# Graph attention with Winograd-form products: in the last row block the scores of C11, C21 and C22 stand together behind the first tile of the seventh product

### Which function is being tuned?

```python
# x: (128, 64, 1024) f32, adj: (128, 64, 64) int, weight, wq, wk: (1024, 1024)
output = jnp.einsum('bni,io->bno', x, weight)
q = jnp.einsum('bni,io->bno', x, wq)
k = jnp.einsum('bni,io->bno', x, wk)
alpha = jnp.einsum('bno,bmo->bnm', q, k)
alpha = jnp.maximum(alpha, 0.0) * (adj != 0)
alpha = softmax(alpha, axis=1)
y = x + jnp.einsum('bnm,bmo->bno', alpha, output)
return (y - mean(y)) / sqrt(var(y) + 1e-5)      # over the last axis
```

### Which lines change?

In the last row block the scores of C11 and C21 are issued behind the first tile of P3, with those of C22, where they stood behind the first tile of P5. They share one increment of `scored`, so the count of `scored` at the end of that block is smaller by one, and the load of `xp` waits for this shared increment.

```diff
         def scored_all(s):
-            return s + (3 if s == SGS - 1 else 1)
+            return s + (2 if s == SGS - 1 else 1)
...
             s = SGS - 1
             sp.wait_ge(attn_stored, 16)
-            sp.wait_ge(scored, scored_all(s) - 2)
+            sp.wait_ge(scored, scored_all(s) - 1)
             sp.wait_ge(t_added, 12 * s + 12)
             load_xp(0)
             load_xp(1)
...
                 for o in range(4):
                     pe.wait_ge(c21_ready, 4 * s + o + 1)
                     product(s, P5, o, psum[:, o, :], True)
+                ready(P3)
+                for o in range(4):
+                    pe.wait_ge(c22_ready, 4 * s + o + 1)
+                    product(s, P3, o, psum[:, o, :], False)
                     if o == 0 and s == SGS - 1:
                         pe.wait_ge(c11_ready, 4 * s + 4)
                         pe.wait_ge(c21_ready, 4 * s + 4)
                         wait(pe, scores_read, s)
                         score_block(B11, y1, True, False)
-                        score_block(B21, y4, False, False).then_inc(scored, 1)
-                ready(P3)
-                for o in range(4):
-                    pe.wait_ge(c22_ready, 4 * s + o + 1)
-                    product(s, P3, o, psum[:, o, :], False)
-                    if o == 0 and s == SGS - 1:
+                        score_block(B21, y4, False, False)
                         pe.wait_ge(c22_ready, 4 * s + 4)
                         score_block(B22, y3, False, False).then_inc(scored, 1)
```

### Where does the old version spend its time?

How to read it: one execution, slowest core, us unless ns; L and a number is a source line. 1 busy time by engine, 2 the same in 40 slices (tenths; PEclk the granted TensorE clock), 3 DMA queues, 4 the chain that set the end, 5 groups by cost and what they waited for, 6 DMA issues and landing times.

```text
span 1437.3 us, 21042 instructions
## 1 busy us (share of the span) xinstructions
PE 1426.9 (99%) x8280; PEld 1151.6 (80%) x8280; DVE 898.1 (62%) x1328; ACT 548.2 (38%) x851; POOL 398.0 (28%) x296
## 2 busy tenths in 40 slices
PE   9999999999999999999999999999999999999997
PEld 7888888888888888888888777787777778777775
DVE  7986363644536364453787766666776666677665
ACT  5645131332413233241353343444434344443433
POOL 0004040220404022040454332342333234243321
PEclk9999999999999999999999999999999999999999
DMA  8100310303131030313434245553444555444443
GB/s 293 66 1 30 117 46 1 132 30 118 45 112 50 2 132 30 118 45 104 147 90 127 83 131 179 178 178 129 144 139 133 179 178 172 129 148 142 131 150 147
DMA packets 137842, 161.82 MB, mean 113 GB/s; under 512 B 83856, under 2 KB 85904, under 8 KB 137744
## 3 DMA queue, kind: packets, MB, share of 16 engines
q1 hardware_dynamic: 137744, 160.47, 33.9%
HBM read 124.78 MB, written 35.65 MB: 112 GB/s over the span
## 4 chain that ended last, share of the span: by engine, by line
PE 99%; DMA 0%; ACT 0%; issue 0%; DVE 0%; SPq 0%; DVEq 0%
PE psum L393 30%; PE psum L394 30%; PE psum L395 30%; PE psum L466 4%; PE psum L495 4%; DMA wb<-wk_t 0%; ACT rows L773 0%; SPq L254 0%; ACT rows L840 0%; DVE rows L849 0%; DVE mr L846 0%; ACT mr L635 0%; SPq L257 0%; DVE shift L1121 0%; DVE stats L1107 0%
## 5 line engine op out<-in xcount | busy, mean ns | idle before, releaser
L393 PE MATMUL psum<-mc,vop 128*128 128x512 f32 x896 | 351.0, 392 | 0.0
L393 PE MATMUL psum<-op,mc 128*128 128x512 f32 x896 | 349.5, 390 | 0.0
L394 PE MATMUL psum<-mc,vop 128*128 128x512 f32 x896 | 349.1, 390 | 0.0
L395 PE MATMUL psum<-op,mc 128*128 128x512 f32 x896 | 348.6, 389 | 0.0
L394 PE MATMUL psum<-op,mc 128*128 128x512 f32 x896 | 348.6, 389 | 0.0
L395 PE MATMUL psum<-mc,vop 128*128 128x512 f32 x896 | 348.6, 389 | 0.0
L1237 POOL TENSOR_TENSOR op_raw<-xr 128x512 f32<-128x512 f32 x64 | 98.9, 1578 | 537.4 <-PE psum L395 537.4
L393 PEld LDWEIGHTS psum<-mc,vop 128*128 128x128 f32 x896 | 168.2, 188 | 48.9 <-issue 13.8
L395 PEld LDWEIGHTS psum<-mc,vop 128*128 128x128 f32 x896 | 168.2, 188 | 35.3
L393 PEld LDWEIGHTS psum<-op,mc 128*128 128x128 f32 x896 | 168.2, 188 | 35.2
L395 PEld LDWEIGHTS psum<-op,mc 128*128 128x128 f32 x896 | 168.2, 188 | 34.9
(11 more groups left out here) (83 smaller groups left out, 1517.6 us busy)
## 6 DMA issues: line engine op xcount, KB each, us to landing
xr<-x_t SPq DMA_DIRECT2D x128, 256.0 KB, 5.5
rows<-x SPq DMA_DIRECT2D x64, 512.0 KB, 4.5
out<-rows SPq DMA_DIRECT2D x63, 512.0 KB, 4.3
xp<-x_t SPq DMA_DIRECT2D x64, 256.0 KB, 3.1
xp<-x_t SPq DMA_DIRECT2D x128, 128.0 KB, 3.6
t_raw<-x_t SPq DMA_DIRECT2D x28, 256.0 KB, 3.2
wa<-wq_t SPq DMA_DIRECT2D x16, 256.0 KB, 6.9
wb<-wk_t SPq DMA_DIRECT2D x16, 256.0 KB, 6.9
```

The source lines that it names most:

```text
L393: nc.tensor.matmul(dst, left[0], right[0], start=first, stop=False, skip_group_check=chain)
L394: nc.tensor.matmul(dst, left[0], right[1], start=False, stop=False, skip_group_check=chain)
L395: return nc.tensor.matmul(dst, left[1], right[0], start=False, stop=last, skip_group_check=chain)
```

### What were the times without the change?

| | us |
|---|---|
| time, median of 3 runs | 1438.57 (1438.39 to 1438.61) |
| time of the profiled execution | 1439.06 |
| its span | 1437.3 |
| TensorE matmul busy | 1426.9 (99%) |
| VectorE busy | 898.1 (62%) |
| ScalarE busy | 548.2 (38%) |
| GpSimd busy | 398.0 (28%) |

### What was expected?

The prediction took TensorE, without slack where the last row block ends and the value products begin, to bound the kernel: -0.4 + 1.0 + 3.8 = +4.4 us, a little less if xp lands sooner, so 1442.7 us, between 1440.8 and 1444.4.

### What happened to the run time?

About level: a run takes 0.4% more time than it did.

The changed kernel took 1444.78 us (median of 7 runs, 1442.65 to 1445.38) beside 1438.61 us before (7 runs, 1438.23 to 1438.94): 6.2 us more, a ratio of 1.004 with a 95% interval of 1.003 to 1.0049. The forecast was 1442.7 us with a range up to 1444.4, so the direction held and the size did not. The profiled execution of the changed kernel took 1445.25 us, with a span of 1443.5 us, against 1439.06 and 1437.3.

A forecast was written before the change was run, and what follows sets the result against it.

The forecast's parts named there:

- One switch from products to scores saved: On TensorE in the last row block, one switch from products to scores and back is removed: 0.4 us off.
- A wait for C22's first sum: Before the seventh product, TensorE arrives at about 736.0 but needs a sum VectorE ends at 737.0: plus 1.0 us.
- Landing and VectorE's chain: Before the second value product, the later xp load, rounding and VectorE's sums make it start at T + 14.9 (T: scores' end): plus 3.8 us.
- Behind it both engines are late alike, and no further wait arises.: Behind the start of the second value product, nothing more is added to the loss.
- The sum: Over the whole change: -0.4 + 1.0 + 3.8 = +4.4 us, a little less if xp lands sooner.
- The way to no change: At the value products, fast xp and uncontended VectorE remove the second wait: 0.6 us left, 1439.2 us; within 0.2% chance 0.13.

### Why was the prediction right in direction and too small in size?

The change made the kernel slower because the load of the value stage's first operands (`xp`), which overwrites blocks that the moved scores still read, starts 13.9 us later. With the load's wait alone moved and every score in its old place, the kernel took 1442.13 us against 1438.81, 3.3 us more. With the new order of scores but the load early (two score blocks computed from other data), it took 1439.7 us, 0.9 us more. The rest of the 6.2 us is mainly a stretch at half TensorE clock behind the waits, 1.6 us.

- **One switch from products to scores saved, forecast 0.4 us.** Held within 0.1 us: one stretch of 192 score matmuls has one gap ahead and one 0.43 us matmul behind it, where there were two of each. By starts the scores with their switches take about 0.3 us less.
- **A wait for C22's first sum, forecast 1.0 us.** Held: TensorE lost 1.15 us (starts at 735.55 and 736.93, less one interval of 0.23), behind VectorE's second weight split (the low part of a block of weights), as forecast. The end of the scores was forecast at 745.6 and came at 745.70.
- **Landing and VectorE's chain, forecast 3.8 us.** The forecast: the load of `xp` waits for the end of the scores, lands 6.9 us later, is rounded, and VectorE then needs 7.4 us to the second C12 sum, for which the second value product waits. The mechanism held; the sum held by luck, with two errors that cancel. `xp` landed 7.3 us behind the scores, not 6.9, and VectorE started at 8.0 us, not 7.5; its chain to the second C12 sum then took 6.8 us (753.70 to 760.49), not 7.4, since its low part of B11 took 1.22 us where it had taken 1.78. The second value product came 14.8 us behind the scores, forecast 14.9. The loss fell in two waits, 1.66 us before the first value product and 2.12 before the second, 3.8 us together.
- **"Behind it both engines are late alike, and no further wait arises."** This is the step that failed. No further wait arose, but the matmuls themselves slowed: the granted clock was 0.54 in the 3.7 us behind the second wait, which is 1.2 GHz in nearly all of it, and the 24 matmuls up to the scores of C12 took 7.27 us by starts instead of 5.67, a term of 1.6 us that the sum lacked. I priced idle time on TensorE as its length alone, because the granted clock read 1.00 in every stretch of the kernel before that I had looked at (727.9 to 801 us); there TensorE never idled. With the load's wait alone moved, TensorE waited 2.1 us at the same place, the clock stayed at 1.00, and the 24 matmuls took 5.70 us. So it is the clock, and not the work beside them, that makes them slow. With sixteen unused matmuls put into the two waits of the changed kernel, the clock stayed at 1.00 in the profile, and the kernel took 1443.3 us, 1.7 us nearer to before by the medians.
- **The sum.** 1.15 + 1.66 + 2.12 + 1.60 - 0.3 = 6.2 us, the measured difference of the spans. It leaves out a few terms of 0.1 to 0.2 us that cancel: the 12 matmuls behind each of the first two waits take 2.62 us where 12 in a row took 2.50, and TensorE reached this stage 0.18 us sooner. The forecast had 4.4 us of it, and shaded it to 4.1 for an earlier landing, which was the wrong way.
- **The way to no change**, `xp` landing 5.5 us behind the scores and VectorE at its pace without GpSimd beside it, did not come about: the fastest landing of `xp` in any of these profiles with a late load was 6.6 us.

The Trainium skill, page "TensorE: Matmul & The Clock Gate", Part 1, gives two clocks of the array, 1.2 and 2.4 GHz, and 426.7 ns from start to start of 512-column matmuls at the lower. This case's trace agrees, with 0.43 us. By the same page and part of the Trainium skill the array is throttled unless it has been active. The trace of the changed kernel agrees in that the clock fell to 0.54 behind a wait of 2.1 us. But with the load's wait alone moved, TensorE also waited 2.1 us and the clock stayed at 1.00, so the sentence does not tell these two apart.

The changed kernel's runs lie in two groups, 1442.65 and 1443.10 us, and five from 1444.54 to 1445.38. The two lower ones are near the runs of the kernel with the sixteen unused matmuls (1443.02 to 1443.95). That the clock did not fall in them is likely, not shown: neither was profiled.

### What carries over to other kernels?

When work of a full engine is moved behind other work, ask first what buffer it reads and who waits to overwrite it: here 3.9 us of scores moved by 12 us, and a load with landing time, a rounding and a chain of sums behind it moved by 14. Of those 14 us, 3.8 reached TensorE: before, ScalarE did not come to the loaded data until 745.08 and never waited for it, but the VectorE work that now waits for the load had ended just in time (second C12 sum at 755.9, the product that needs it at 756.07). And where TensorE is otherwise busy without a gap, price a wait of about 2 us as here, at its length plus a possible 1.6 us at half clock, and expect the runs to spread.

### What did the runs show of the hardware?

- A short idle time of TensorE can be followed by half the clock, and its length did not decide it alone. In the changed kernel waits of 1.7 and 2.1 us, with 12 matmuls between them, came with a fall (granted 0.54 over the next 3.7 us). With the load waiting for the scores of C11 and C21 only, one wait of 2.0 us behind full work did too (granted 0.57 over the next 4.0 us). With the load's wait alone moved there were 1.0 and 2.1 us with 12 matmuls between them, and the clock stayed at 1.00. The wait of 1.15 us for C22's first sum came with no fall in any of the four profiles that have it.
- The fall came behind the wait, not in it: the granted clock read 1.00 in both waits of about 2 us that it followed. After the single wait of 2.0 us the first two matmuls were 0.33 and 0.35 us apart and only then 0.43.
- Kernels with waits of 2 us spread by 1.9 to 3.4 us from run to run, while the one with the waits filled spread by 0.9, and so did the kernel before.
- The same six transfers of `xp` landed 6.6 us behind the end of the scores with the load's wait alone moved, and 7.3 us in the changed kernel (3.7 and 4.4 us behind the start of the last issue). In both the DMA queue had stood idle before, and the next six transfers were issued right behind. I have no cause for the difference.
